# A batch's scatter sent in two parts during the following slot, with two row buffers

## The chip, the cores and the metric

The kernel runs on one core of a Trainium2 chip. The metric is the device time in microseconds of one execution, as the median of several runs. Engines are TensorE (PE; its weight loads are PEld), VectorE (DVE), ScalarE (ACT), GpSimd (POOL) and SyncE (SP, which here only starts DMAs).

## What is computed

Eight batches of 1024 tokens with 29 features are embedded to 128 values, a class token is put in front, and two attention layers of 8 heads follow, each with a layer norm and a residual. Then comes a mixture of 64 experts: each token goes to its two best experts, as long as the expert's capacity of 512 rows lasts.

```python
h = _L0_tok_ref(x, L0_tok_W)                                   # embedding + positions
h = concatenate([cls_tok, h])                                  # 1025 tokens
h = h + _L0_attn_ref(_layernorm(h), ...)                       # layer 0
# layer 1 and the experts:
x = x + attn(layernorm(x, ln1)) @ wo
x2 = layernorm(x, ln2_g, ln2_b)
probs = softmax(x2 @ wr)
gate_v, gate_i = top_k(probs, 2)
pos = rank of the token within its expert;  keep = pos < C
buf[ef, posc] += x2 * keep
h = gelu(buf @ w1 + b1);  y = h @ w2 + b2
out = x + sum over k of y[ef, posc] * gate * keep
```

## The kernel before

Five engine programs are written out by hand and tied by semaphores. After a prologue come **sixteen slots**, one for each attention layer of each batch, then a tail that routes the last batch, then the experts in pairs, then the sum of the shares.

Slot n = 4 * pair + k. k = 0 and 1 are layer 0 of the pair's two batches, k = 2 and 3 are layer 1 of the same two. A slot has 8 heads (h) of 8 chunks (c); step t = 8 h + c. In each step TensorE computes two blocks of row maxima (three heads ahead), two blocks of scores and one of values; VectorE reduces the maxima (line 1090), ScalarE takes the exponentials (line 1011). The other work of a slot, finishing the previous slot and preparing the next, is put between the steps by the table `STEP` (`EARLY` for k = 1 and 2): for instance `o1` and the statistics `stat0a` to `stat0c` at steps 7 to 9, embedding `e0`, `e1` at 14 and 15, the first normalisation `n1` of ScalarE (line 927) at 13 for k = 1 and 2 and at 22 otherwise.

Slots k = 3 and k = 0 also route a batch (batch 2 * pair, or 2 * pair - 1): its rows `x2` go through TensorE at steps 40 to 46, the expert choice is made on VectorE, and the slot numbers `sidx` and gates are ready at steps 60 and 61 (`routb`, `routc`). `routb` waits for `x2f`, which says that the scatter of the batch before has landed, as it overwrites `sidx` and the columns behind `x2`.

GpSimd works in the order of `pool_slot` (line 1668). At head 0 stands the class share of head 2 (line 1620, it waits for ScalarE's `class_exp`, line 909, at step 3 of each head), then the norms: `norm_both` for k = 1 and 2, `norm_last`, `norm_next` and `expert_input` for k = 3 and 0. All of these wait for VectorE's statistics. `norm_last` writes `x2` and adds the residual (line 1555), which frees the buffer `hb` that VectorE's `e0` writes; TensorE's `e1` matmuls (line 629) come behind that. At the slot's end, for k = 3 and 0, stands the scatter: 9 chunks times 2 experts, 18 indirect DMAs of 128 rows (16 for chunk 0) from `x2w` to `slots_in`, and a wait until all have landed. There is one row buffer, `x2w`, for all batches but the last; `x2z` serves the last one in the tail.

`slots` (line 366) runs slot 0, then a loop three times over k = 1, 2, 3 and the next pair's 0, then slots 13 to 15. The loop's jump back thus lies after slots 4 and 8, and the loop is left after slot 12. GpSimd also fills `shares` with zeros by three DMAs in each loop slot (line 1682).

SyncE issues 14 DMAs for each pair of heads (`stack`, line 416): those for heads 0 and 1 of the next slot follow step 32 (`k1`), and are first read at step 40.

Of the kernel before, what the change touches and what calls it, by code (L numbers as in the profile page):

```python
# [16 lines left out]
P = 128  # L17
# [19 lines left out]
def later(n):  # L37
# [150 lines left out]
def build(nc, x, cls_tok, pe, tokW, wq1, wk1, wv1, bq1, bk1, bv1, wo1, bo1,  # L188
# [3 lines left out]
    with ctx:  # L192
# [85 lines left out]
        x2 = x2w[:, :, 0:D]  # L278
        x2z = sb("x2z", [P, NT, ROW])
        xz = x2z[:, :, 0:D]  # L280
        lg = sb("lg", [P, NT, E])
        mv = sb("mv", [P, NT, 8])
        mi = sb("mi", [P, NT, 8], U32)
# [82 lines left out]
        def slots(eng, slot):  # L366

            slot(Slot(0, 0, prev=False))
            with eng.Fori(0, B // 2 - 1) as r:
                for k in (1, 2, 3):  # L370
                    slot(Slot(r, k))
                slot(Slot(r + 1, 0))
            for k in (1, 2, 3):
                slot(Slot(B // 2 - 1, k, nxt=k < 3, done=True))

        def chain(eng, name, links, count):
# [158 lines left out]
        def _(pe_):  # L535
# [169 lines left out]
            def route(z, name):  # L705

                b = 2 * z.pair if z.k == 3 else 2 * z.pair - 1
                turn(z, name)
                x = Turn(z, name)
                psX, x4 = x.all, x.x4  # L710
                if name in ("xa", "xb"):
                    if name == "xa":
                        pe_.wait_ge(s["x2"], b + 1)
                    for c in range(4):
                        mm = pe_.transpose(x4[:, c, :], x2[:, (1 if name == "xa" else 5) + c, :], ident[:, :])
                elif name == "xc":
                    mm = pe_.transpose(psX[:, 0:P], x2[:, 0, :], ident[:, :])
                elif name == "lga":
                    for c in range(NC):
                        mm = pe_.matmul(psX[:, c * E:(c + 1) * E], ctxT[:, 1 + c, :], wrt[:, :], start=True, stop=True)  # L720
                elif name == "lgb":
                    mm = pe_.matmul(psX[:, 0:E], ctxT[:, 0, :], wrt[:, :], start=True, stop=True)
                elif name in ("posa", "posb"):
                    if name == "posa":
                        pe_.wait_ge(s["oh"], b + 1)
                    for i, c in enumerate(range(1, NT) if name == "posa" else (0,)):
                        o = psX[:, i * E:(i + 1) * E]
                        pe_.matmul(o, lower[:, :], ohs[:, c, :], start=True, stop=False)
                        mm = pe_.matmul(o, ones_bf[:, :], run[:, c, :], start=False, stop=True)
                mm.then_inc(s["xfull"], 1)  # L730
# [335 lines left out]
        def _(dve):  # L1066
# [153 lines left out]
            def route(z, name, link):  # L1220
# [31 lines left out]
                elif name == "routa":  # L1252
                    link(dve.tensor_scalar(keep[:, :, :], pk[:, :, :], float(CAP), None, ALU.is_lt))

                    for k in range(TOPK):
                        dve.tensor_tensor(rt[:, 2 + k, :], keep[:, k, :], valid[:, :], ALU.mult)
                        ins = dve.scalar_tensor_tensor(rt[:, 4 + k, :], e1[:, k, :], float(CAP), pk[:, k, :],
                                                       ALU.mult, ALU.add)
                    link(ins)
                    for k in range(TOPK):  # L1260
                        ins = dve.tensor_scalar(rt[:, 8 + k, :], rt[:, 2 + k, :], -OUT_OF_BOUNDS,
                                                OUT_OF_BOUNDS - CAP, ALU.mult, ALU.add)
                    link(ins)
                elif name == "routb":
                    dve.wait_ge(s["x2f"], b + 1)
                    for k in range(TOPK):
                        ins = dve.tensor_tensor(sidx[:, :, k], rt[:, 4 + k, :], rt[:, 8 + k, :], ALU.add)
                    ins.then_inc(s["sidx"], 1)
                    dve.wait_ge(s["tok"], b + 1)
                    dve.tensor_copy(x2w[:, :, D], token[:, :])  # L1270
                    dve.tensor_copy(x2w[:, :, D + 3], e1[:, 0, :])
                elif name == "routc":

                    dve.wait_ge(s["ge"], b + 1)
                    link(dve.tensor_scalar(rt[:, 2, :], rt[:, 1, :], 1.0, None, ALU.add))
                    link(dve.reciprocal(rt[:, 3, :], rt[:, 2, :]))
                    dve.wait_ge(s["sidx"], b + 1)
                    link(dve.tensor_tensor(rt[:, 4, :], rt[:, 3, :], rt[:, 1, :], ALU.mult))
                    for k in range(TOPK):
                        ins = dve.tensor_tensor(x2w[:, :, D + 1 + k], rt[:, 3 + k, :], keep[:, k, :], ALU.mult)  # L1280
                    ins.then_inc(s["gated"], 1)
                    dve.wait_ge(s["gated"], b + 1)
                    dve.tensor_scalar(token[:, :], token[:, :], float(TOK), None, ALU.add).then_inc(s["tok"], 1)
# [101 lines left out]
            def scaled(lo, hi):  # L1385
                for c in range(lo, hi):
# [138 lines left out]
        def _(pool):  # L1525
# [77 lines left out]
            def norm_last(z):  # L1603

                w = (z.k - 1) % 2
                norm(2 * z.n, G[:, w], x2[:, :, :], hb[:, w])

            def expert_input(z):
                b = 2 * z.pair if z.k == 3 else 2 * z.pair - 1
                pool.wait_ge(s["ln"], 2 * z.n + 1)  # L1610
                pool.tensor_tensor(x2[:, :, :], x2[:, :, :], g2[:, :].unsqueeze(1).broadcast_to([P, NT, D]),
                                   ALU.mult).then_inc(s["x2g"], 1)
                pool.wait_ge(s["x2g"], b + 1)
                pool.tensor_tensor(x2[:, :, :], x2[:, :, :], c2[:, :].unsqueeze(1).broadcast_to([P, NT, D]),
                                   ALU.add).then_inc(s["x2"], 1)

            def class_share(n, w, h):
# [23 lines left out]
            def scatter(b, rows=x2w, some=range(NT), first=True, last=True, residual=False):  # L1641
# [6 lines left out]
                for c in some:  # L1648
                    rows_of = slice(0, P if c else CLS_ROWS)
                    for k in range(TOPK):  # L1650
                        pool.indirect_dma_start(  # L1651
                            out=slots_in, out_offset=bass.IndirectOffsetOnAxis(ap=sidx[rows_of, c, k:k + 1], axis=0),
                            in_=rows[rows_of, c, :], in_offset=None, bounds_check=last_slot,
                            oob_is_err=False).then_inc(s["scat"], 16)
                if residual:
                    pool.wait_ge(s["lx"], 2)
                    pool.tensor_tensor(G[:, 1], G[:, 1], hb[:, 1], ALU.add).then_inc(s["res"], 1)
                if last:
                    pool.wait_ge(s["scat"], 16 * NT * TOPK * b + 16 * NT * TOPK)
                    pool.sem_inc(s["x2f"], 1)  # L1660

            def clear_slots(lo, hi):

# [4 lines left out]
            def pool_slot(z):  # L1668
                n = z.n
                w = z.k % 2  # L1670
                for h in range(H):
                    if h + 2 < H:
                        class_share(n, w, h + 2)
                    elif z.nxt:
# [3 lines left out]
                        rest = E - CLEARED_0 - CLEARED_1  # L1678
                        clear_slots(E - rest + h * rest // H, E - rest + (h + 1) * rest // H)
                    if z.prev and z.nxt and 2 <= h < 2 + CLEAR and not z.done:  # L1680
                        at = (CLEAR * (z.n - 1) + h - 2) * CAP
                        pool.dma_start(shares[bass.ds(at, CAP), :].rearrange("(p c) d -> p (c d)", p=P),
                                       zero[:, 0:SC * D]).then_inc(s["blank"], 16)
                    if h == 0 and z.k in (1, 2):
# [4 lines left out]
                        norm_next(z)  # L1689
                    if h == 0 and z.prev and z.k in (3, 0):  # L1690
                        expert_input(z)
                    if h == 4 and z.prev and z.k in (3, 0):
                        running(2 * z.pair if z.k == 3 else 2 * z.pair - 1)
                        ranks(2 * z.pair if z.k == 3 else 2 * z.pair - 1, z.turn("posb"))
                if not z.prev:
                    pool.wait_ge(s["zeroed"], 16 * E)
                if z.prev and z.k in (3, 0):
                    if z.nxt:
                        scatter(2 * z.pair if z.k == 3 else 2 * z.pair - 1)
                    else:  # L1700
                        scatter(B - 2, some=range(5), last=False)
                    if z.k == 0:
                        for i in range(2):
                            pool.wait_ge(s["resd%d" % i], 16 * z.pair)

            pool.wait_ge(s["x"], 16)
            clear_slots(0, CLEARED_0)
# [4 lines left out]
            slots(pool, pool_slot)  # L1712
            pool.wait_ge(s["lvar"], 1)
            pool.tensor_tensor(sm[:, 4, :], sm[:, 0, :], consts[:, 0, :], ALU.pow).then_inc(s["lpow"], 1)
            scatter(B - 2, some=range(5, NT), first=False)
            scatter(B - 1, x2z, some=range(NT - 2), last=False)
            pool.sem_inc(s["near"], 1)
            scatter(B - 1, x2z, some=range(NT - 2, NT), first=False, residual=True)
            def send(e, i):
                pool.wait_ge(s["yo"], e + 3)  # L1720
                pool.wait_ge(s["tick"], e + (B + 1))
# [74 lines left out]
```

## Time and profile before

| | |
|---|---|
| Runs | 2530.29, 2542.85, 2538.53 us, median 2538.53 |
| Profiled execution | 2538.92 us, span of the core 2537.2 us |
| Mean granted TensorE clock | 0.944 of full speed |
| Busy | PE 92%, DVE 75%, ACT 62%, PEld 51%, POOL 33% |
| GpSimd's scatter (line 1651) | 144 DMAs, 126 of them from `x2w` |

Full speed of TensorE's clock is 2.4 GHz, the other level 1.2 GHz; a granted clock between 0.5 and 1 is a mean over a stretch with both. A row of the timeline holds the start in us, the duration in us, the engine, the line, the operation, what it writes and reads, how often, and in brackets the engine's idle time just before it and what ended that. A row of the windows view holds the stretch A:B in us from the span's start, its length, then the busy time and the count of PE, PEld, DVE, ACT and POOL, then the granted clock, the mean busy share of the DMA queues, and the GB/s that they moved.

### The profile page before, as it was taken

What the parts mean: (1) busy time and instruction counts of PE and PEld (TensorE: products, weight loads), DVE (VectorE), ACT (ScalarE), POOL (GpSimd) and SP (SyncE); (2) the same over time, 40 slices, a digit from 0 to 9 for tenths busy, and PEclk for the clock granted to TensorE, in tenths of its full rate; (3) what the DMA queues carried; (4) which work ended last, traced back from release to release, by engine and by line L of the source; (5) the groups of instructions that cost most, each with busy time, mean ns of one, the idle gap of its engine ahead of it and who ended that gap; (6) DMA issues with size and microseconds to landing.
All of it is one profiled execution on the core that took longest, in us unless ns stands there. A gap on an engine that the chain in (4) does not pass through costs nothing. (4 is left out here: it accounts for less than half of the span.)

```text
span 2537.2 us, 58022 instructions
## 1 busy us (share of the span) xinstructions
PE 2329.8 (92%) x18253; PEld 1286.1 (51%) x18253; DVE 1903.5 (75%) x3602; ACT 1574.9 (62%) x3212; POOL 826.9 (33%) x1142
## 2 busy tenths in 40 slices
PE   7899999998899999998999999989999499999992
PEld 3334444443444444443444444434444299999992
DVE  2778788887878887877888888878895355656655
ACT  1277777776677777676787767767777043443430
POOL 4032020425230212525010325230122545565652
PEclk8699999999999999898999999999999799999996
DMA  5332213131312112121202131212111244443446
GB/s 168 68 103 71 52 24 53 34 56 36 55 31 44 39 39 48 40 47 30 52 19 52 32 57 30 52 22 40 29 24 29 69 122 125 125 135 122 139 129 229
DMA packets 116550, 169.32 MB, mean 67 GB/s; under 512 B 32231, under 2 KB 68203, under 8 KB 116288
## 3 DMA queue, kind: packets, MB, share of 16 engines
q1 hardware_dynamic: 95488, 130.37, 22.5%
q0 software_dynamic: 20800, 35.67, 4.3%
q8 instruction: 139, 2.28, 0.4%
q14 instruction: 123, 1.01, 0.1%
HBM read 70.61 MB, written 60.04 MB: 51 GB/s over the span
## 5 line engine op out<-in xcount | busy, mean ns | idle before, releaser
L1090 DVE TENSOR_REDUCE mxu<-ps 128x1 f32<-128x1024 f32 x1024 | 1237.9, 1218 | 192.3 <-PE ps L569 182.8
L1011 ACT ACTIVATE pr<-ps 128x512 f32<-128x512 f32 x2048 | 1108.1, 594 | 354.5 <-PE ps L596 330.6
L596 PE MATMUL ps<-qst,kst 64*128 64x512 f32 x2048 | 802.8, 469 | 21.0 <-ACT pr L1011 16.9
L569 PE MATMUL ps<-kst,qst 64*128 64x512 f32 x2048 | 791.2, 467 | 25.5 <-DVE mxu L1090 20.1
L606 PE MATMUL psV<-pr,vt 128*32 128x256 f32 x8192 | 677.2, 403 | 0.1
L569 PEld LDWEIGHTS ps<-kst,qst 64*128 64x128 f32 x2048 | 321.9, 194 | 331.7 <-DVE mxu L1090 155.4
L596 PEld LDWEIGHTS ps<-qst,kst 64*128 64x128 f32 x2048 | 332.5, 191 | 49.6 <-ACT pr L1011 31.2
L606 PEld LDWEIGHTS psV<-pr,vt 128*32 128x32 f32 x8192 | 163.8, 109 | 361.0 <-issue 261.9
L1620 POOL TENSOR_TENSOR Ut<-vcb,Ut 128x128 f32<-128x128 f32 x128 | 52.9, 417 | 844.5 <-ACT Ut L909 829.0
L1724 POOL DMA_INDIRECT shares<-hb,oidx x256 | 257.3, 1005 | 83.9 <-issue 83.6
L882 PE MATMUL ps<-ctxT,pr 128*128 128x128 f32 x2048 | 240.0, 276 | 0.3 <-DMA ctxT<-in_w 0.2
L882 PEld LDWEIGHTS ps<-ctxT,pr 128*128 128x128 f32 x2048 | 235.8, 192 | 3.2 <-DMA ctxT<-in_w 1.0
L1061 ACT ACT_TABLE_LOAD x32 | 41.1, 1283 | 299.0 <-PE ps L874 299.0
L1464 DVE CAST kh<-ps 128x512 fp32r<-128x512 f32 x64 | 44.0, 688 | 199.5 <-PE ps L864 199.3
L1061 ACT ACTIVATE pr<-ps,b1t 128x512 f32<-128x512 f32 x256 | 155.5, 696 | 0.7
L1651 POOL DMA_INDIRECT slots_in<-x2w,sidx x126 | 123.7, 982 | 40.0 <-issue 40.0
L872 PE MATMUL ps<-kh,qh 128*128 128x512 f32 x256 | 116.1, 454 | 6.5 <-DVE ql L1470 5.1
L873 PE MATMUL ps<-kh,ql 128*128 128x512 f32 x256 | 102.6, 401 | 0.0
L874 PE MATMUL ps<-kl,qh 128*128 128x512 f32 x256 | 102.3, 399 | 0.0
L872 PEld LDWEIGHTS ps<-kh,qh 128*128 128x128 f32 x256 | 79.6, 311 | 16.6 <-ACT pr L1061 16.0
L1627 POOL TENSOR_TENSOR ohs<-oh 128x576 bf16<-128x576 f32 x7 | 9.9, 1415 | 218.7 <-DVE oh L1245 218.7
L873 PEld LDWEIGHTS ps<-kh,ql 128*128 128x128 f32 x256 | 80.9, 316 | 0.2
(315 smaller groups left out, 2622.2 us busy)
## 6 DMA issues: line engine op xcount, KB each, us to landing
slots_in<-zero POOLq DMA_DIRECT2D x64, 264.0 KB, 3.9
N<-slots_in SPq DMA_DIRECT2D x64, 264.0 KB, 2.7
qst<-qh SPq DMA_DIRECT2D x256, 64.0 KB
kst<-kh SPq DMA_DIRECT2D x256, 64.0 KB
nT<-in_w SPq DMA_DIRECT2D x64, 256.0 KB, 2.9
ctxT<-in_w SPq DMA_DIRECT2D x64, 256.0 KB, 3.6
shares<-zero POOLq DMA_DIRECT2D x36, 256.0 KB, 2.4
qst<-ql SPq DMA_DIRECT2D x128, 64.0 KB
```

The lines of the kernel that those rows point to most:

```text
L569: pe_.matmul(ps[:, BANKS + 2 * (t % 2) + i, :], qst[half, h // 2, c * P:(c + 1) * P], kst[half, h // 2, 512 * i:512 * i + 512], start=True ...
L596: pe_.matmul(ps[:, z.bank((t, i)), :], kst[half, h // 2, c * P:(c + 1) * P], qst[half, h // 2, 512 * i:512 * i + 512], start=True, stop=Tr ...
L606: mm = pe_.matmul(psV[32 * j:32 * j + 32, 0:256], vt[:, w, c, h, :], pr[:, t % 4, 256 * j:256 * j + 256], start=(c == 0), stop=(c == NC - 1))
L872: pe_.matmul(ps[:, f, :], w1h[i][:, f:F:FC], xh[i], start=True, stop=False)
L873: pe_.matmul(ps[:, f, :], w1l[i][:, f:F:FC], xh[i], start=False, stop=False)
L874: pe_.matmul(ps[:, f, :], w1h[i][:, f:F:FC], xl[i], start=False, stop=True).then_inc(s["hp"], 1)
L882: mm = pe_.matmul(ps[:, 4 + i, c * P:(c + 1) * P], hid[i][:, f, c * P:(c + 1) * P], w2t[i][:, f, :], start=(f == 0), stop=(f == FC - 1))
L1011: act.activation(pr[:, t % 4, 512 * i:512 * i + 512], ps[:, z.bank((t, i)), :], ACT.Exp, scale=SCALE).then_inc(s["exp"], 1)
L1061: act.activation(hid[i][:, f, :], ps[:, f, :], ACT.Gelu_apprx_tanh, bias=b1t[:, f, bass.ds(e, 1)]).then_inc(s["gl"], 1)
L1090: dve.tensor_reduce(mxu[:, w, h, c, 0:1], ps[:, first:first + 2, :].rearrange("p b s -> p (b s)"), AX_X, ALU.max).then_inc(s["p1u"], 1)
L1651: pool.indirect_dma_start(out=slots_in, out_offset=bass.IndirectOffsetOnAxis(ap=sidx[rows_of, c, k:k + 1], axis=0), in_=rows[rows_of, c, : ...
L1724: pool.indirect_dma_start(out=shares, out_offset=bass.IndirectOffsetOnAxis(ap=oidx[:, i, c:c + 1], axis=0), in_=yout[i][:, c, :], in_offse ...
```

## The change

The scatter of a batch leaves the end of its own slot. Its first four chunks (8 DMAs) are issued at the beginning of the following slot, the other five (10 DMAs) at head 2 of that slot for k = 0 and at head 1 for k = 1, and the landing is awaited at head 4. So that rows stay in place while the next batch is normalised, slots k = 3 use `x2w` and slots k = 0 use `x2z`. The loop over slots now goes over k = 2, 3, 0, 1, with slots 0 and 1 ahead of it and 14 and 15 behind, and the zero DMAs start at slot 2.

```diff
+FIRST_CHUNKS = 4
+        rows = {3: x2w, 0: x2z}
         def slots(eng, slot):
             slot(Slot(0, 0, prev=False))
+            slot(Slot(0, 1, done=True))
             with eng.Fori(0, B // 2 - 1) as r:
-                for k in (1, 2, 3):
+                for k in (2, 3):
                     slot(Slot(r, k))
-                slot(Slot(r + 1, 0))
-            for k in (1, 2, 3):
+                for k in (0, 1):
+                    slot(Slot(r + 1, k))
+            for k in (2, 3):
                 slot(Slot(B // 2 - 1, k, nxt=k < 3, done=True))
...
-                        mm = pe_.transpose(x4[:, c, :], x2[:, (1 if name == "xa" else 5) + c, :], ident[:, :])
+                        mm = pe_.transpose(x4[:, c, :], rows[z.k][:, (1 if name == "xa" else 5) + c, 0:D], ident[:, :])
...
-                    dve.tensor_copy(x2w[:, :, D], token[:, :])
-                    dve.tensor_copy(x2w[:, :, D + 3], e1[:, 0, :])
+                    dve.tensor_copy(rows[z.k][:, :, D], token[:, :])
+                    dve.tensor_copy(rows[z.k][:, :, D + 3], e1[:, 0, :])
...
+            dve.wait_ge(s["x2f"], B - 1)
             scaled(0, 5)
             scaled(5, NT)
...
-                norm(2 * z.n, G[:, w], x2[:, :, :], hb[:, w])
+                norm(2 * z.n, G[:, w], rows[z.k][:, :, 0:D], hb[:, w])
...
-                if last:
-                    pool.wait_ge(s["scat"], 16 * NT * TOPK * b + 16 * NT * TOPK)
-                    pool.sem_inc(s["x2f"], 1)
+
+            def landed(b):
+                pool.wait_ge(s["scat"], 16 * NT * TOPK * b + 16 * NT * TOPK)
+                pool.sem_inc(s["x2f"], 1)
...
+                late = z.prev and z.k in (0, 1) and not (z.done and z.k == 1)
+                b, source = (2 * z.pair - 2, x2w) if z.k == 0 else (2 * z.pair - 1, x2z)
                 for h in range(H):
+                    if h == 0 and late:
+                        scatter(b, source, some=range(FIRST_CHUNKS))
                     if h + 2 < H:
                         class_share(n, w, h + 2)
...
-                        at = (CLEAR * (z.n - 1) + h - 2) * CAP
+                        at = (CLEAR * (z.n - 2) + h - 2) * CAP
...
                     if h == 0 and z.prev and z.k in (3, 0):
                         expert_input(z)
+                    if h == 2 - z.k and late:
+                        scatter(b, source, some=range(FIRST_CHUNKS, NT), first=False)
+                    if h == 4 and late:
+                        landed(b)
...
-                if z.prev and z.k in (3, 0):
-                    if z.nxt:
-                        scatter(2 * z.pair if z.k == 3 else 2 * z.pair - 1)
-                    else:
-                        scatter(B - 2, some=range(5), last=False)
-                    if z.k == 0:
-                        for i in range(2):
-                            pool.wait_ge(s["resd%d" % i], 16 * z.pair)
+                if not z.nxt:
+                    scatter(B - 2, x2w, some=range(5))
+                if z.prev and z.k == 0:
+                    for i in range(2):
+                        pool.wait_ge(s["resd%d" % i], 16 * z.pair)
...
-            scatter(B - 2, some=range(5, NT), first=False)
-            scatter(B - 1, x2z, some=range(NT - 2), last=False)
+            scatter(B - 2, x2w, some=range(5, NT), first=False)
+            landed(B - 2)
+            scatter(B - 1, x2z, some=range(NT - 2))
             pool.sem_inc(s["near"], 1)
             scatter(B - 1, x2z, some=range(NT - 2, NT), first=False, residual=True)
+            landed(B - 1)
```

## Rows read from the trace of the kernel before

**Rows 1.** Windows view, head 1's mark to head 2's, slots 1, 5, 9, 13.

```profile
239.39:252.56 13.17, 12.76 (x108) 5.51 (x106) 11.33 (x16) 11.52 (x27) 9.73 (x13) 1.00 0.01 2
713.10:731.08 17.98, 14.07 (x108) 5.71 (x106) 12.12 (x16) 11.78 (x27) 10.86 (x18) 0.81 0.01 2
1192.86:1211.04 18.18, 14.64 (x107) 5.54 (x106) 12.06 (x15) 11.94 (x28) 10.86 (x18) 0.81 0.01 2
1662.58:1682.44 19.86, 14.41 (x107) 5.55 (x106) 12.11 (x15) 11.91 (x28) 12.56 (x20) 0.83 0.01 2
```

**Rows 2.** Windows view, the same heads of slots 3, 7, 4, 8, 12.

```profile
457.84:473.06 15.22, 14.27 (x117) 6.24 (x115) 14.72 (x27) 9.33 (x21) 9.56 (x10) 0.89 0.14 41
936.27:952.93 16.66, 15.71 (x117) 6.75 (x115) 15.11 (x27) 9.42 (x20) 9.87 (x12) 0.80 0.12 37
580.49:601.52 21.03, 16.30 (x117) 7.50 (x115) 13.85 (x27) 9.42 (x20) 12.63 (x18) 0.76 0.12 37
1063.12:1080.53 17.41, 15.58 (x117) 7.26 (x115) 14.16 (x27) 9.32 (x21) 10.79 (x15) 0.80 0.11 35
1537.69:1555.03 17.34, 15.52 (x117) 7.26 (x115) 14.15 (x27) 9.33 (x20) 10.85 (x15) 0.80 0.12 35
```

**Rows 3.** Timeline of GpSimd: slot 1, the scatter after slot 3, that after slot 4.

```profile
238.41 0.21 POOL L1574 TENSOR_TENSOR sm<-st 128x9 f32<-128x9 f32 x1 [12.58 <-DVE st L1126]
...
559.62 0.98 POOL L1651 DMA_INDIRECT slots_in<-x2w,sidx  x1 [0.62 <-issue]
...
583.99 0.41 POOL L1620 TENSOR_TENSOR Ut<-vcb,Ut 128x128 f32<-128x128 f32 x1 [1.58 <-DMA slots_in<-x2w,sidx]
...
688.37 0.96 POOL L1651 DMA_INDIRECT slots_in<-x2w,sidx  x1 [0.53 <-issue]
...
710.03 0.97 POOL L1651 DMA_INDIRECT slots_in<-x2w,sidx  x1 [0.30 <-issue]
715.37 0.41 POOL L1620 TENSOR_TENSOR Ut<-vcb,Ut 128x128 f32<-128x128 f32 x1 [4.37 <-issue]
715.75 0.21 POOL L1574 TENSOR_TENSOR sm<-st 128x9 f32<-128x9 f32 x1
```

**Rows 4.** Timeline of ScalarE in slots 1 and 5, of TensorE in 3 and 4.

```profile
243.42 0.49 ACT L927 ACTIVATE N<-hb,sm 128x128 f32<-128x128 f32 x1 [0.88 <-POOL sm L1586]
...
720.62 0.49 ACT L927 ACTIVATE N<-hb,sm 128x128 f32<-128x128 f32 x1 [4.37 <-POOL sm L1586]
...
465.09 1.12 PE L629 MATMUL ps<-tokw,xT 29*128 29x128 f32 x8 [0.95 <-DVE hb L1161]
...
591.53 2.04 PE L629 MATMUL ps<-tokw,xT 29*128 29x128 f32 x8 [4.73 <-DVE hb L1161]
```

**Rows 5.** TensorE behind slot 4's jump; windows of last heads, slots 4, 8, 11, 12, 5.

```profile
691.19 0.49 PE L569 MATMUL ps<-kst,qst 64*128 64x512 f32 x1 [2.52 <-issue]
...
679.22:698.79 19.57, 14.71 (x124) 6.04 (x123) 15.20 (x44) 9.58 (x22) 8.59 (x11) 0.91 0.35 61
1158.15:1178.61 20.46, 17.00 (x125) 7.02 (x124) 15.40 (x44) 9.70 (x22) 9.37 (x11) 0.75 0.32 58
1505.06:1523.47 18.41, 15.82 (x125) 6.56 (x124) 15.34 (x44) 9.69 (x21) 7.68 (x10) 0.81 0.28 54
1632.64:1648.35 15.71, 14.10 (x125) 6.31 (x124) 15.04 (x44) 9.41 (x22) 5.63 (x8) 0.89 0.21 37
799.20:812.16 12.96, 12.84 (x125) 6.16 (x124) 12.12 (x26) 9.30 (x22) 0.42 (x1) 1.00 0.19 33
```

**Rows 6.** Slot 4: a stack DMA in SyncE's timeline; window from head 4's mark.

```profile
636.97 0.59 SPq L427 DMA_DIRECT2D kst<-kl  x1
...
632.96:648.77 15.81, 15.81 (x131) 8.31 (x129) 11.71 (x22) 10.21 (x22) 1.00 (x2) 0.89 0.58 102
```

**Rows 7.** Windows view, head 0's mark to head 1's, slot 3 and slot 4.

```profile
443.61:457.84 14.23, 13.96 (x125) 6.99 (x123) 12.40 (x23) 10.22 (x23) 1.32 (x7) 1.00 0.17 29
566.28:580.49 14.21, 13.94 (x125) 6.99 (x122) 12.42 (x23) 10.21 (x22) 10.86 (x12) 1.00 0.31 78
```

More of the change, by code:

```diff
@@ L714, in route @@
                     for c in range(4):
-                        mm = pe_.transpose(x4[:, c, :], x2[:, (1 if name == "xa" else 5) + c, :], ident[:, :])
+                        mm = pe_.transpose(x4[:, c, :], rows[z.k][:, (1 if name == "xa" else 5) + c, 0:D], ident[:, :])
                 elif name == "xc":
-                    mm = pe_.transpose(psX[:, 0:P], x2[:, 0, :], ident[:, :])
+                    mm = pe_.transpose(psX[:, 0:P], rows[z.k][:, 0, 0:D], ident[:, :])
                 elif name == "lga":
@@ L1279, in route @@
                     for k in range(TOPK):
-                        ins = dve.tensor_tensor(x2w[:, :, D + 1 + k], rt[:, 3 + k, :], keep[:, k, :], ALU.mult)
+                        ins = dve.tensor_tensor(rows[z.k][:, :, D + 1 + k], rt[:, 3 + k, :], keep[:, k, :], ALU.mult)
                     ins.then_inc(s["gated"], 1)
@@ L1605, in norm_last @@
                 w = (z.k - 1) % 2
-                norm(2 * z.n, G[:, w], x2[:, :, :], hb[:, w])
+                norm(2 * z.n, G[:, w], rows[z.k][:, :, 0:D], hb[:, w])
             def expert_input(z):
                 b = 2 * z.pair if z.k == 3 else 2 * z.pair - 1
+                here = rows[z.k][:, :, 0:D]
                 pool.wait_ge(s["ln"], 2 * z.n + 1)
-                pool.tensor_tensor(x2[:, :, :], x2[:, :, :], g2[:, :].unsqueeze(1).broadcast_to([P, NT, D]),
+                pool.tensor_tensor(here, here, g2[:, :].unsqueeze(1).broadcast_to([P, NT, D]),
                                    ALU.mult).then_inc(s["x2g"], 1)
                 pool.wait_ge(s["x2g"], b + 1)
-                pool.tensor_tensor(x2[:, :, :], x2[:, :, :], c2[:, :].unsqueeze(1).broadcast_to([P, NT, D]),
+                pool.tensor_tensor(here, here, c2[:, :].unsqueeze(1).broadcast_to([P, NT, D]),
                                    ALU.add).then_inc(s["x2"], 1)
@@ L1639, in ranks, with scatter @@
                 ins.then_inc(s["ohp"], 1)
-            def scatter(b, rows=x2w, some=range(NT), first=True, last=True, residual=False):
+            def scatter(b, source, some=range(NT), first=True, residual=False):
                 if first:
@@ L1652, in scatter @@
                             out=slots_in, out_offset=bass.IndirectOffsetOnAxis(ap=sidx[rows_of, c, k:k + 1], axis=0),
-                            in_=rows[rows_of, c, :], in_offset=None, bounds_check=last_slot,
+                            in_=source[rows_of, c, :], in_offset=None, bounds_check=last_slot,
                             oob_is_err=False).then_inc(s["scat"], 16)
```

## The prediction

> **What bounds the kernel now.** I read the page first: TensorE is busy for 92% of the span, so the sixteen attention slots run at TensorE's pace, and what GpSimd does matters only where TensorE, ScalarE or VectorE waits for it. The list of waits names two places outside the steady pattern: ScalarE's first normalisation (line 927) waiting for GpSimd's `norm_both`, and TensorE's second embedding group (line 629) waiting for VectorE. I then cut the attention stage with the windows view at ScalarE's sixteen times eight `class_exp` instructions (line 909, step 3 of each head, below "the mark"), so that equal heads of different slots stand beside each other. A head is named by its two marks: h1 to h2 is the stretch from the mark of head 1 to that of head 2.
>
> Slots k = 1. In slot 1, which follows no scatter, h1 to h2 takes 13.17 us; in slots 5, 9 and 13, which do follow one, it takes 17.98, 18.18 and 19.86 us, with a granted clock of 0.81 to 0.83 in place of 1.00 [rows 1]. The timeline shows why. Without a scatter `norm_both` starts at 238.41, 1.0 us before its slot's h1 mark (239.39), and it waited for VectorE's statistics: that is its due time. In slot 5 the scatter issues 18 DMAs from 688.37 to 710.03 (one every (710.03 - 688.37) / 17 = 1.27 us), GpSimd then waits for the landing, and the next class share comes only at 715.37, followed by `norm_both` at 715.75 [rows 3]. Due was 713.10 - 1.0 = 712.1, so it is 3.6 us late. ScalarE's idle time ahead of line 927 grows from 0.88 to 4.37 us [rows 4].
>
> Slots k = 0. Here the scatter of slot 3 runs from 559.62, its landing is awaited until 583.99 [rows 3], and `norm_last` follows it, due at 580.49 - 1.0 = 579.5 and so some 4.9 us late, since it starts right behind the class share of 583.99 (0.41 us). Its residual sum (line 1555) sets free the buffer that VectorE's embedding writes; TensorE's second embedding group waits 4.73 us for that, against 0.95 us in slot 3, which has no scatter ahead of it [rows 3, 4]. In h1 to h2 this is 21.03, 17.41 and 17.34 us in slots 4, 8 and 12 against 15.22 us in slot 3 (slot 11 is the same) and 16.66 in slot 7 [rows 2].
>
> **The change, part by part.** The sum is made against the profiled execution's own 2538.92 us, 0.4 us above the median of the runs.
>
> *First part of the scatter, 4 chunks, 8 DMAs, at head 0.* It waits for the same two semaphores and starts where all 18 started, since only the head of the next slot stands between. Its last DMA ends 7 x 1.27 + 0.97 = 9.9 us after the first: at 569.5 in slot 4 (due 579.5), at 698.3 in slot 5 (due 712.1). Slack of 10 us or more: both norms start on time. What is late next is what slots 1 and 3 show, VectorE's statistics, so I take their heads as the value after. k = 1: (17.98 + 18.18 + 19.86) - 3 x 13.17 = **-16.5 us**. k = 0: 55.78 now; after, two like slot 3 and one like slot 7, 47.1: **-8.7 us**, with -10.1 (three like slot 3) and -5.8 (three like slot 7) as its ends.
>
> *Second part, 10 DMAs, 12.7 us of GpSimd.* In k = 0 it stands at head 2, behind `norm_next`, `expert_input` and class share 4, which share a queue and are therefore not moved; behind it stand the later blank DMAs and class share 5, which is read at step 52, after the mark at 648.77 [rows 6]. In k = 1 it stands at head 1 behind `norm_both` and class share 3, and ahead of class share 4, which is read at step 44, more than two heads later. Hidden in both, so **0**. If the cover were gone it would cost what it overhangs, at most 12.7 us a slot. Its transfers meet SyncE's stack DMAs in k = 0: the last for the first pair of heads is issued at 636.97, and its first reader, step 40, comes 5/8 of 15.81 us after 632.96, at 642.9 [rows 6]. That leaves 5.9 us for a landing, and scatter traffic raised the DMA share of an h0 to h1 stretch only from 0.17 to 0.31 of 14.2 us, 2 us of all queues together [rows 7]. I take 0; upper end 2 us a slot.
>
> *Landing awaited at head 4.* Issued two heads earlier it has long come; behind the wait stand `running` and `ranks`, which wait for VectorE later still. The one consumer of `x2f` is VectorE's step 60. **0**. The second row buffer removes the reason for the early wait, and adds no instruction. VectorE's new wait in the tail is for batch 5's landing, a slot and more before: 0. The blank DMAs start one slot later and end one slot later, far ahead of the wait for them: 0.
>
> *The loop turn.* Before, the jump back lies between k = 0 and k = 1, after slots 4 and 8. There TensorE stood 2.52 us on "issue" and h7 to h0' took 19.57 and 20.46 us, against 15.71 in slot 12, where the loop is left, and 18.41 in slot 11 [rows 5]. The three such heads now sum to 55.74. Without a jump I take the middle of 15.71 and 18.41, 17.06, three times: 51.2, **-4.6 us**, ends -8.6 and -0.5. The jump appears between k = 1 and k = 2, after slots 5 and 9, where h7 to h0' took 12.96 us at clock 1.00 [rows 5]. Its price there has no row. Lower bound: the 2.52 us of idle TensorE; upper bound 20.46 - 12.96 = 7.5 us, all that the dearest old turn shows. I take the mean of 19.57 - 15.71 and 20.46 - 15.71, 4.3 us, since those compare two stretches of one kind: **+8.6 us** for two, ends +5.0 and +15.0. GpSimd and ScalarE pay theirs too, but neither has work due at that place.
>
> *Sum:* 2538.9 - 16.5 - 8.7 - 4.6 + 8.6 = 2517.7; against the median, **2517.5 us**, 0.8% less. After the attention stage nothing changes, and it starts when the last slot ends, so the gain should carry through.
>
> **Rivals.**
> (1) *The turn is dear at its new place and no cheaper at the old one.* For it: low-clock stretches come and go in equal heads (0.75 to 0.91 in rows 5) and could sit there anyway. -16.5 - 5.8 - 0.5 + 15.0 = -7.8, so 2530.7; within 0.5%.
> (2) *All low clocks go with the stalls:* -16.5 - 10.1 - 8.6 + 5.0 = -30.2, so 2508.3. For it: slots 1 and 3 show 1.00 and 0.89 where the stalled ones show 0.76 to 0.83 [rows 1, 2].
> (3) *Slower: GpSimd's descriptor work and VectorE block each other in the new place.* The six second parts stand in heads where VectorE is dense (about 0.8 busy). If each of 10 DMAs held VectorE up for its 0.97 us there, a part costs 0.8 x 9.7 = 7.8 us, six cost 47 us: 2564. It decides for slower from 21.2 / 6 = 3.5 us a part. Against it: with ten of the old scatter's DMAs beside it h0 to h1 took 14.21 us with VectorE 12.42 busy, without them 14.23 and 12.40 [rows 7]. The Trainium skill (SBUF — State Buffer, Who interferes with whom) names such a lock: VectorE copies in their two-port mode, or operations with two SBUF inputs, and GpSimd keep each other out for a whole instruction, reductions never. By that rule the few small VectorE copies could hold up descriptors and the 1.2 us maxima could not, which agrees with the row.
> (4) *The change doesn't do what it says:* GpSimd is not what both stalls wait for, they stay, and only the jump moves: -4.6 + 8.6 = +4.0, so 2542.5. Against it: both idle times name the chain, and the lateness of 3.6 and 4.9 us fits their growth by 3.5 and 3.8 us.
>
> **How the numbers follow.** Forecast 0.65, (1) 0.14, (2) 0.13, (3) 0.04, (4) 0.04. The forecast's own range is 2512 to 2524. Reaching to (1) and (2): 2507 to 2531, which also takes in the spread of the runs shown, some 6 us either way. A measurement of this kernel tells about 0.5%, 12.7 us, from no change, so faster means below 2525.8: most of the forecast (0.60), (2) (0.13), a few hundredths of (1): 0.76. Slower: (3), some of (4): 0.05. The rest, 0.19, within.
>
> **What would show it.** Right: in slots 5, 9, 13 `norm_both` starts 1.0 us before the h1 mark, behind a wait for VectorE, and h1 to h2 is near 13.2; in slots 4, 8, 12 it is 15.2 to 16.7 and the embedding wait near 0.95; GpSimd issues 8 DMAs, later 10, and finds the landing done; "issue" idle on TensorE lies after slots 5 and 9. Wrong: h7 to h0' of slots 5 and 9 over 20 us; the heads that hold the second parts (h3 to h4 in k = 0, h2 to h3 in k = 1) longer than before; or TensorE waiting for `stk0` at head 5 of k = 0.

## The result and the profile after

| | before | after |
|---|---|---|
| Median of the runs beside each other | 2534.66 us (2530.29 to 2542.85) | 2509.79 us (2507.45 to 2510.88) |
| Ratio, 95% interval | | 0.9895 (0.9874 to 0.9916) |
| Profiled execution, span | 2538.92, 2537.2 us | 2508.84, 2507.1 us |
| Mean granted TensorE clock | 0.944 | 0.955 |

The kernel is faster by 1.05%, some 27 us by the ratio; forecast were 21 us and 2517.5 us. The measured time lies inside the wide range of 2507 to 2531, which reaches to the rivals, and below the forecast's own range of 2512 to 2524. The instructions are the same (18253 matmuls, 3602 on VectorE, 1142 on GpSimd), line numbers have moved by 4 to 6 (909 is now 913, 927 is 931, 1651 is 1657).

The windows view of the kernel after, head 1's mark to head 2's: slots 5 and 9 (k = 1), then 4 and 8 (k = 0). They answer to [rows 1, 2].

```profile
704.43:717.59 13.16, 12.75 (x108) 5.53 (x106) 11.31 (x16) 11.51 (x27) 11.81 (x15) 1.00 0.02 4
1170.24:1183.40 13.16, 12.75 (x108) 5.51 (x106) 11.33 (x16) 11.51 (x27) 11.81 (x15) 1.00 0.02 4
...
578.58:595.28 16.70, 15.75 (x117) 7.28 (x115) 14.79 (x27) 9.40 (x20) 9.55 (x10) 0.80 0.13 38
1047.59:1062.79 15.20, 14.25 (x117) 6.42 (x115) 14.64 (x27) 9.41 (x20) 9.56 (x10) 0.89 0.14 42
```

In slots 5 and 9, 17.98 and 18.18 us have become 13.16; in slots 4 and 8, 21.03 and 17.41 have become 16.70 and 15.20. Slot 13 has 13.16 us too, slot 12 has 15.18. GpSimd's timeline of the kernel after says why; it answers to [rows 3]: first the last DMA of the first part in slot 4 and `norm_last`, then in slot 5 the first part, `norm_both`, and the second part with the class share behind it.

```profile
564.00 0.97 POOL L1657 DMA_INDIRECT slots_in<-x2w,sidx  x1 [0.30 <-issue]
565.00 0.42 POOL L1626 TENSOR_TENSOR Ut<-vcb,Ut 128x128 f32<-128x128 f32 x1
577.61 0.21 POOL L1551 TENSOR_TENSOR sm<-st 128x9 f32<-128x9 f32 x1 [12.19 <-DVE st L1130]
...
692.36 0.97 POOL L1657 DMA_INDIRECT slots_in<-x2z,sidx  x1 [0.30 <-issue]
693.35 0.43 POOL L1626 TENSOR_TENSOR Ut<-vcb,Ut 128x128 f32<-128x128 f32 x1
703.46 0.21 POOL L1579 TENSOR_TENSOR sm<-st 128x9 f32<-128x9 f32 x1 [9.68 <-DVE st L1130]
...
726.74 0.97 POOL L1657 DMA_INDIRECT slots_in<-x2z,sidx  x1 [0.30 <-issue]
727.72 0.44 POOL L1626 TENSOR_TENSOR Ut<-vcb,Ut 128x128 f32<-128x128 f32 x1
```

Both norms now start 1.0 us before their h1 mark (577.61 against 578.58, 703.46 against 704.43), after GpSimd has been idle for 12.19 and 9.68 us waiting for VectorE. The stalls behind them are back at the size of slots 1 and 3, in the timelines of ScalarE and TensorE of the kernel after (before: 4.37 and 4.73 us [rows 4]):

```profile
708.47 0.49 ACT L931 ACTIVATE N<-hb,sm 128x128 f32<-128x128 f32 x1 [0.88 <-POOL sm L1591]
...
585.84 1.83 PE L633 MATMUL ps<-tokw,xT 29*128 29x128 f32 x8 [0.95 <-DVE hb L1165]
```

The jump has moved and is dearer. The timeline of TensorE after, behind slot 5, and windows of the last heads: slots 4 and 8, which now don't jump, and 5 and 9, which do; they answer to [rows 5].

```profile
794.82 0.79 PE L573 MATMUL ps<-kst,qst 64*128 64x512 f32 x1 [2.17 <-issue]
...
674.25:690.16 15.91, 13.32 (x125) 5.90 (x124) 15.15 (x44) 9.38 (x21) 5.72 (x8) 1.00 0.22 43
1140.07:1155.98 15.91, 13.32 (x125) 5.91 (x124) 15.15 (x44) 9.40 (x21) 5.72 (x8) 1.00 0.23 41
785.63:803.50 17.87, 15.58 (x125) 6.80 (x124) 12.04 (x26) 9.60 (x22) 0.42 (x1) 0.81 0.29 50
1250.29:1267.93 17.64, 15.42 (x124) 6.75 (x123) 12.01 (x26) 9.59 (x22) 0.42 (x1) 0.81 0.29 52
```

The heads that hold the second parts are about as long as before. Windows of the kernel before, h3 to h4 of slot 4 and h2 to h3 of slot 5:

```profile
615.28:632.96 17.68, 15.41 (x108) 5.60 (x106) 14.29 (x18) 11.68 (x25) 9.04 (x8) 1.00 0.17 45
731.08:746.13 15.05, 14.46 (x108) 5.42 (x105) 11.17 (x16) 12.43 (x28) 1.10 (x2) 1.00 0.06 20
```

and of the kernel after:

```profile
609.13:626.81 17.68, 15.42 (x108) 5.59 (x106) 14.26 (x18) 11.67 (x26) 15.16 (x14) 1.00 0.21 51
717.59:732.64 15.05, 14.46 (x108) 5.41 (x105) 11.30 (x17) 12.42 (x27) 8.78 (x10) 1.00 0.13 40
```

GpSimd's busy time rises by 6 and 8 us in them and VectorE's stays within 0.13 us. In slot 13 the head is 0.3 us longer than before (15.05 against 14.74), but it is so in the run turn_only too. One VectorE instruction does pay. It lies in the next head, h4 to h5, of slots 4, 8 and 12, beside the last DMA of the second part. VectorE's and GpSimd's timelines of slot 4 after, then the same VectorE instruction in the run seven_chunks, where the second part is over by then:

```profile
629.39 1.17 DVE L1173 TENSOR_SCALAR bd<-headmask,qkc 128x8 f32<-128x8 f32 x1
629.10 0.97 POOL L1657 DMA_INDIRECT slots_in<-x2w,sidx  x1 [0.30 <-issue]
...
630.43 0.23 DVE L1173 TENSOR_SCALAR bd<-headmask,qkc 128x8 f32<-128x8 f32 x1
```

It takes some 1.17 us in place of 0.23 in all three slots, in both traces of the changed kernel. In slots 8 and 12 that costs nothing: the head is 15.69 and 15.63 us long, and 15.64 and 15.67 in seven_chunks. In slot 4 the head's clock differs between the two (0.80 against 0.89), so that they can't be compared there. The 130 reductions of maxima that meet a scatter DMA in the attention slots take at most 1.23 us, as do those that meet none.

### The profile page after: what moved, and what is told of

Its sections match the earlier page's. It is cut to its first block and busy times, and to the rows that moved or that the text cites. A ratio compares the mean times of both kernels' runs of the same rounds, so it can differ in the third digit from the quotient of the medians.

```text
span 2507.1 us, 58018 instructions
## 1 busy us (share of the span) xinstructions
PE 2314.1 (92%) x18253; PEld 1282.5 (51%) x18253; DVE 1904.9 (76%) x3602; ACT 1573.8 (63%) x3212; POOL 826.7 (33%) x1142
## 5 line engine op out<-in xcount | busy, mean ns | idle before, releaser
L573 PE MATMUL ps<-kst,qst 64*128 64x512 f32 x2048 | 781.0, 461 | 29.2 <-DVE mxu L1094 21.9
L600 PE MATMUL ps<-qst,kst 64*128 64x512 f32 x2048 | 792.3, 463 | 9.4 <-ACT pr L1015 5.2
L610 PE MATMUL psV<-pr,vt 128*32 128x256 f32 x8192 | 668.6, 399 | 0.1
L600 PEld LDWEIGHTS ps<-qst,kst 64*128 64x128 f32 x2048 | 328.4, 189 | 40.3 <-ACT pr L1015 21.1
L878 PEld LDWEIGHTS ps<-kl,qh 128*128 128x128 f32 x256 | 79.8, 312 | 0.4
```

Of the source, the lines that this page charges most:

```text
L573: pe_.matmul(ps[:, BANKS + 2 * (t % 2) + i, :], qst[half, h // 2, c * P:(c + 1) * P], kst[half, h // 2, 512 * i:512 * i + 512], start=True ...
L600: pe_.matmul(ps[:, z.bank((t, i)), :], kst[half, h // 2, c * P:(c + 1) * P], qst[half, h // 2, 512 * i:512 * i + 512], start=True, stop=Tr ...
L610: mm = pe_.matmul(psV[32 * j:32 * j + 32, 0:256], vt[:, w, c, h, :], pr[:, t % 4, 256 * j:256 * j + 256], start=(c == 0), stop=(c == NC - 1))
L878: pe_.matmul(ps[:, f, :], w1h[i][:, f:F:FC], xl[i], start=False, stop=True).then_inc(s["hp"], 1)
```

## The seams: a better unit than the head

The experiments made me read the traces by **seams**: h7 to h0' of a slot plus h1 to h2 of the next (h0 to h1 between them is 14.2 us in all traces). Each term is the sum of two rows of the windows view; three seams of each kind are added up, and terms and sums are rounded each for itself.

| us | k=3 to 0: 3-4, 7-8, 11-12 | k=0 to 1: 4-5, 8-9, 12-13 | k=1 to 2: 5-6, 9-10, 13-14 |
|---|---|---|---|
| before | 36.9 + 35.9 + 35.7 = 108.6 | 37.6 + 38.6 + 35.6 = 111.8 | 26.1 + 26.2 + 25.9 = 78.2 |
| before, second trace | 37.1 + 35.7 + 36.7 = 109.5 | 38.5 + 38.4 + 35.6 = 112.6 | 78.2 |
| turn_only | 36.9 + 35.7 + 35.5 = 108.0 | 37.0 + 35.9 + 35.7 = 108.7 | 31.5 + 30.8 + 26.1 = 88.4 |
| before_unrolled | 37.0 + 36.9 + 36.0 = 109.9 | 35.4 + 35.5 + 35.7 = 106.6 | 78.1 |
| late_k1_only | 35.6 + 37.8 + 35.7 = 109.1 | 29.1 + 29.1 + 31.6 = 89.7 | 88.4 |
| late_k0_only | 31.1 + 31.1 + 31.1 = 93.3 | 35.4 + 35.5 + 35.7 = 106.7 | 87.0 |
| one_part | 34.7 + 34.5 + 34.6 = 103.8 | 33.6 + 33.7 + 33.7 = 101.0 | 87.2 |
| after | 35.2 + 31.1 + 31.1 = 97.4 | 29.1 + 29.1 + 29.1 = 87.2 | 31.0 + 30.8 + 26.1 = 87.9 |
| unrolled | 32.4 + 31.0 + 31.0 = 94.3 | 28.9 + 28.9 + 30.4 = 88.2 | 78.3 |

## The experiments

Each ratio is to the kernel before, in runs beside it. The medians of the kernel before beside which they stand are 2535.6 us (turn_only, late_k1_only, late_k0_only, after_again), 2534.5 us (one_part, seven_chunks, unrolled, unrolled_embed_later) and 2534.2 us (landed_at_once, before_unrolled, before_again).

**turn_only.** Only the loop is turned, on the kernel before.

```diff
             slot(Slot(0, 0, prev=False))
+            slot(Slot(0, 1, done=True))
             with eng.Fori(0, B // 2 - 1) as r:
-                for k in (1, 2, 3):
+                for k in (2, 3):
                     slot(Slot(r, k))
-                slot(Slot(r + 1, 0))
+                for k in (0, 1):
+                    slot(Slot(r + 1, k))
```

> The loop goes over k = 2, 3, 0, 1 as after the change, the scatter and the single row buffer stay as before. Theory (the gain is the two GpSimd stalls, the turn of the loop is moved and costs about the same): h7 to h0' of k = 0 falls to about 15.9 us (three times, -8.0 us), that of slots 5 and 9 rises from 13.0 to about 17.8 (+9.6 us), and since the jump no longer holds the other engines up while GpSimd scatters, the stall in slots 5 and 9 grows to that of slot 13 (h1 to h2 19.9 us instead of 18.0, +3.6 us): in all +5 us, ratio 1.002. Rival (a good part of the gain is the new place of the jump): -5 us or more, ratio 0.998 or less.

Ratio 1.0013 (0.9995 to 1.0031), median 2540.1. The turn alone gains nothing: 1.000 lies in the interval. All of the gain is the scatter's. The windows of slots 7 and 8 (h7 to h0', h1 to h2), then 8 and 9, in this kernel:

```profile
1033.23:1049.15 15.92, 13.34 (x125) 5.90 (x124) 15.17 (x44) 9.40 (x22) 5.81 (x8) 1.00 0.24 49
1063.37:1083.13 19.76, 15.34 (x117) 7.25 (x115) 13.43 (x27) 9.32 (x21) 12.25 (x17) 0.83 0.11 34
...
1159.29:1175.21 15.92, 13.45 (x125) 6.00 (x124) 15.16 (x44) 9.39 (x21) 5.84 (x8) 1.00 0.22 42
1189.48:1209.47 19.99, 14.85 (x107) 5.67 (x106) 11.96 (x15) 12.11 (x27) 12.37 (x20) 0.74 0.01 2
```

In slot 8 the stalled head is 19.76 us, though its scatter, its norms and its place are those of the kernel before, where it was 17.41 [rows 2]. What differs is the head ahead of it, 15.92 us here at clock 1.00, and in the kernel before 18.51 us at 0.82:

```profile
1030.39:1048.90 18.51, 15.93 (x125) 6.56 (x124) 15.34 (x44) 9.69 (x22) 7.79 (x10) 0.82 0.30 57
```

The seam is 35.7 here and 35.9 there. What delays TensorE alone while the scatter runs shortens the stall at its end. (In slots 4 and 5, h7 to h0' and h1 to h2 have 18.5 + 18.6 us, where 15.9 + 19.9 was expected: other parts, and a sum that is 1.1 to 1.3 us longer than in the other two seams. There GpSimd waited 3.3 us for the landing, in the other two 1.6 and 1.5.)

**late_k1_only.** The changed kernel, but the scatter of slots k = 3 stays at their end.

```diff
-                late = z.prev and z.k in (0, 1) and not (z.done and z.k == 1)
+                late = z.prev and z.k == 1 and not (z.done and z.k == 1)
...
                 if not z.nxt:
                     scatter(B - 2, x2w, some=range(5))
+                elif z.k == 3:
+                    scatter(2 * z.pair, x2w)
+                    landed(2 * z.pair)
```

> As after the change, but the scatter of slots k = 3 stays whole at its slot's end, with its landing awaited there; only that of slots k = 0 goes in two parts into k = 1. Theory: h1 to h2 of slots 5, 9, 13 is 13.2 us (-16.5 us), that of slots 4, 8, 12 keeps its stall (17.3 to 21.0), the turn adds 1.6: -15 us, ratio 0.994. Rival (the two stalls are one: removing either moves the other): the gain here is either nearly the whole 25 us or under 8 us.

Ratio 0.9951 (0.9930 to 0.9972), median 2524.7: 12 us by the ratio where 15 were expected.

**late_k0_only.** The same for the other scatter.

```diff
-                late = z.prev and z.k in (0, 1) and not (z.done and z.k == 1)
+                late = z.prev and z.k == 0
...
+                if z.prev and z.k == 0:
+                    scatter(2 * z.pair - 1, x2z)
+                    landed(2 * z.pair - 1)
```

> As after the change, but the scatter of slots k = 0 stays whole at its slot's end, with its landing awaited there; only that of slots k = 3 goes in two parts into k = 0. Theory: h1 to h2 of slots 4, 8, 12 falls to 15.2 to 16.7 us (-8.7 us), that of slots 5, 9, 13 is 19.9 us as in slot 13 before (+3.6), the turn adds 1.6: -3.5 us, ratio 0.9985. Rival (the two stalls are one): as above, nearly 25 us or nothing at all.

Ratio 0.9949 (0.9929 to 0.9968), median 2524.1: 13 us by the ratio where 3.5 were expected. In the seams each edit removes one kind of stall and leaves the other as it was (93.3 beside 106.7, 109.1 beside 89.7; turn_only, with both, has 108.0 and 108.7), so the two stalls are independent within 2 us, and the rival falls. My price of the k = 0 stall was too small: against turn_only its three seams fall by 14.7 us (108.0 to 93.3), those of k = 1 by 19.0 (108.7 to 89.7). By the ratios both are worth about 0.6% against turn_only.

**after_again.** The changed kernel unchanged.

> The changed kernel once more, for a second trace of it. Theory (some 10 us of the difference between the two traces sit in heads that the change doesn't touch and are low-clock stretches that fall by chance): ratio 0.990 again, h1 to h2 and h7 to h0' as in the first trace within 0.3 us wherever the clock is the same, but the heads with a clock below 1.00 in slots 0 to 4 change. Rival (the pattern of the clock belongs to the program): the same heads have the same clock.

Ratio 0.9874 (0.9847 to 0.9900), median 2505.4. All seams but one are those of the first trace within 0.2 us; one of the jump is 31.9 in place of 30.8. The heads with a clock below 1.00 are the same ones in both traces in slots 1 to 8, 11 and 12, but in slots 0, 9, 10, 13 and 14 some differ. So neither theory holds in full: the pattern is largely repeated from one execution to the next and still shifts here and there.

**one_part.** All 18 DMAs in the first part.

```diff
-FIRST_CHUNKS = 4
+FIRST_CHUNKS = 9
```

> The changed kernel with all 9 chunks (18 DMAs) in the first part; the landing is still awaited at head 4 and the two row buffers stay. Theory (what the norms waited for was GpSimd's issue time, 18 x 1.27 us, and on top of it the wait for the landing): the last DMA ends 22.6 us after the first, the norms were due 19.9 us after it, so they start about 3 us late in six slots, h1 to h2 near 17 to 18 us in place of 13.2 and 15.2, and the time lies between both kernels: +14 to +20 us against the changed kernel, ratio to before 0.995 to 0.998. Rival (the landing alone was in the way, not the issue): as the changed kernel, ratio 0.988 to 0.990.

Ratio 0.9971 (0.9954 to 0.9987), median 2529.3: 21 us slower than seven_chunks beside it, a little over what was expected. GpSimd's timeline in slot 8, whose h1 mark is at 1052.06:

```profile
1052.76 0.97 POOL L1657 DMA_INDIRECT slots_in<-x2w,sidx  x1 [0.30 <-issue]
1053.75 0.43 POOL L1626 TENSOR_TENSOR Ut<-vcb,Ut 128x128 f32<-128x128 f32 x1
1054.12 0.22 POOL L1551 TENSOR_TENSOR sm<-st 128x9 f32<-128x9 f32 x1
```

`norm_last` was due at 1051.1 and starts 3.0 us late, with no wait in between. A seam with the whole stall and neither a jump nor a low clock in its first part is 35.7 us (turn_only, slots 7 and 8). Of the k = 0 seam's excess over 31.1 us, 3.4 of 4.6 us are still there, of the k = 1 seam's over 29.1, 4.6 of 6.6. In such a seam the scatter's issue time is thus the larger part of the stall and the awaited landing the rest. In slots 5 and 9 of the kernel before it was not so: there the last DMA ended at 711.00 and 1190.08 us, ahead of the due times 712.1 and 1191.9, and what stood between it and the class share (4.37 and 4.70 us) made the norm late.

**seven_chunks.** 14 DMAs in the first part.

```diff
-FIRST_CHUNKS = 4
+FIRST_CHUNKS = 7
```

> The changed kernel with 7 chunks (14 DMAs) in the first part. Theory: they end 13 x 1.27 + 0.97 = 17.5 us after the first, 2.4 us ahead of the due time, so both norms are on time and nothing changes against 4 chunks, ratio 0.988 to 0.990. Rival (part one costs in proportion to its DMAs, by its queue or its traffic): 3/5 of what 9 chunks cost, +8 us or more, ratio 0.992 or more.

Ratio 0.9886 (0.9862 to 0.9911), median 2508.1, seams 97.3 and 87.3 where the change has 97.4 and 87.2. The cost is not in proportion to the DMAs of the first part: 14 are free, 18 bring back 21 us. The cuts after 4 and after 7 chunks, which both end before the due time, cost the same.

**landed_at_once.** The landing is awaited right behind the second part.

```diff
                         scatter(b, source, some=range(FIRST_CHUNKS, NT), first=False)
-                    if h == 4 and late:
-                        landed(b)
+                        landed(b)
```

> The changed kernel with the landing awaited right behind the second part (head 2 for k = 0, head 1 for k = 1) in place of head 4. Theory (nothing stands behind it that is due soon): no change against the changed kernel, ratio 0.987 to 0.990. Rival (the later landing is part of the gain): +5 us or more, ratio 0.991 or more.

Ratio 0.9900 (0.9880 to 0.9919), median 2508.8: the place of that wait is free as well.

**unrolled.** The changed kernel with its loop over slots written out.

```diff
-            with eng.Fori(0, B // 2 - 1) as r:
+            for r in range(B // 2 - 1):
```

> The changed kernel with the loop over slots written out, so that no engine jumps in the attention stage. Theory (each jump costs 4.8 us at its new place, h7 to h0' 17.7 against 12.9 us): -9.6 us against the changed kernel, about 2499, ratio to before 0.986, and h7 to h0' of slots 5 and 9 at 12.9. Rival (a program twice as long pays as much for fetching instructions elsewhere): no change, ratio 0.989.

Ratio 0.9825 (0.9798 to 0.9851), median 2494.7, 11 to 15 us below the changed kernel's two medians and 13 us below seven_chunks, which ran beside it. The last heads of slots 5 and 9:

```profile
782.82:795.71 12.89, 12.72 (x125) 6.04 (x124) 12.04 (x26) 9.31 (x22) 0.42 (x1) 1.00 0.19 31
1243.79:1256.68 12.89, 12.71 (x125) 6.04 (x124) 12.04 (x26) 9.31 (x21) 0.42 (x1) 1.00 0.19 32
```

The jump's 9.7 us are gone from the seams. This kernel beats both, and no other that I ran is as fast.

**before_unrolled.** The same edit in the kernel before.

> The kernel before, with only the loop over slots written out. The two loops that do jump show the jump's price in different company: behind the old one the scatter runs on. Theory (what delays TensorE while the scatter runs, a jump or a low-clock stretch, is paid for by the stall that ends with the scatter anyway): h7 to h0' plus h1 to h2 of the pairs of slots 4 and 5, 8 and 9 falls from 37.6 and 38.7 us to the 35.6 of slots 12 and 13, so -3 to -5 us, ratio 0.998 to 0.999. Rival (the old jump cost its 4 to 4.8 us in full, as forecast): -8 us or more, ratio 0.997 or less, and the stalls in slots 5 and 9 stay at 18.0.

Ratio 0.9960 (0.9946 to 0.9974), median 2525.7: 8 to 10 us, twice what I expected, and by the ratio inside the rival's bound. But the stalls did not stay: windows of the kernel, slots 4 and 5, then 8 and 9, h7 to h0' and h1 to h2.

```profile
675.07:690.92 15.85, 14.08 (x125) 6.31 (x124) 15.35 (x44) 9.40 (x21) 5.63 (x8) 0.89 0.21 40
705.15:724.70 19.55, 14.62 (x107) 5.54 (x106) 12.13 (x15) 11.92 (x27) 12.37 (x20) 0.83 0.01 2
...
1146.01:1161.84 15.83, 14.06 (x125) 6.21 (x124) 15.33 (x44) 9.41 (x22) 5.62 (x8) 0.89 0.20 36
1176.08:1195.77 19.69, 14.63 (x107) 5.55 (x106) 12.09 (x15) 11.91 (x28) 12.54 (x20) 0.83 0.01 2
```

h7 to h0' lost 3.7 and 4.6 us, and h1 to h2 gained 1.6 and 1.5 back (17.98 and 18.18 before). The two seams lost 5.3 us, 2.6 us for each jump, against 4.9 us each for the jumps between k = 1 and 2, which nothing hides.

What is left of the old jump is GpSimd's own. In the kernel before, GpSimd stood idle for 4.37 us between the last DMA and the class share in slot 5, put down to "issue" [rows 3], and 4.70 us in slot 9. Without the jump it is 1.49 and 1.46 us, and the landing ends it:

```profile
708.44 0.41 POOL L1620 TENSOR_TENSOR Ut<-vcb,Ut 128x128 f32<-128x128 f32 x1 [1.49 <-DMA slots_in<-x2w,sidx]
```

GpSimd jumps too, behind the scatter and ahead of the late norm, and loses some 3 us there (4.37 - 1.49 = 2.9, 4.70 - 1.46 = 3.2). That lies on the chain that ends the stall, while TensorE's jump lies beside it. So the seam pays GpSimd's jump and not TensorE's.

The spans of the two traces differ by 12.8 us, and the seams of k = 0 to 1 are 5.2 of them. The heads outside the seams are 14.2 us shorter, 10.6 of it in heads that have a low clock in one of the traces (20 such heads in the kernel before, 10 here); the seams of k = 3 to 0 take 1.3 us back and the part behind the last mark 4.7. These heads have no jump in either kernel; why they differ is open.

**before_again.** The kernel before once more.

> The kernel before once more, for a second trace. Theory: h7 to h0' of slot n plus h1 to h2 of slot n + 1 is 35.5 to 37 us where a scatter lies between and no jump, whatever the clock was in either; the two alone move by up to 2.7 us against each other. Rival (clock and stall add up): their sum moves as much as its parts.

One time, 2546.0 us. Slots 7 to 8 have 15.9 + 19.8 here and 18.5 + 17.4 in the first trace, 35.7 and 35.9 in sum, which is the theory. Slots 11 to 12 have 15.9 + 20.8 = 36.7, 1.0 more than in the first trace, so the sum moves a little as well, but less than its parts (2.5 and 3.5).

**unrolled_embed_later.** In unrolled, the embedding and its statistics one step later.

```diff
-    "e0": 14, "e1": 15, "stat1a": 16, "stat1b": 17, "stat1c": 18,
+    "e0": 15, "e1": 16, "stat1a": 17, "stat1b": 18, "stat1c": 19,
```

> As the run with the loop written out, and the embedding (e0, e1) and its statistics one step later, 15 to 19 in place of 14 to 18. Theory (the 0.95 us that TensorE's second embedding group still waits is the same chain over line 1555, only shorter): the wait is gone in six slots, h1 to h2 of k = 3 and 0 falls from 15.2 to about 14.2, partly by the low-clock stretch that follows it: -6 us against the run without it. Rival (norm_next is due at once behind it): GpSimd's and ScalarE's normalisation comes late at step 22 and gives the same back, +-2 us.

Ratio 0.9920 (0.9895 to 0.9944), median 2517.3: 23 us slower than unrolled. Both expectations missed; the rival had the late normalisation right, but not its size. ScalarE and TensorE in slot 4:

```profile
605.48 1.26 ACT L931 ACTIVATE N<-hb,sm 128x128 f32<-128x128 f32 x3 [1.48 <-POOL sm L1567]
607.27 0.50 PE L600 MATMUL ps<-qst,kst 64*128 64x512 f32 x1 [1.70 <-ACT pr L1015]
```

The wait was not removed: TensorE's second embedding group still waits 0.79 us for VectorE in all six slots, against 0.95 in unrolled. And `norm_next` is now late for step 22, where TensorE waits 1.6 to 1.7 us, and h2 to h3 rises from 13.8 us to between 15.3 and 17.2 in the six slots, 13.3 us in all. The hoped-for gain did not come: h1 to h2 of k = 0 and 3 is 15.2 to 16.9 us, not 14.2. Due times on that chain leave less than one step.

## Why the prediction was right or wrong

**Cause and due times: right.** GpSimd's scatter held the norms up, the first part ends 10 us and more ahead of them, and VectorE is the next late one, as in slots 1 and 3. The two half changes, the 7 and the 9 chunks show it; rival (4) is out.

**Second part, landing, contention at 0: right in time.** The heads that hold them are unchanged to 0.05 us (but for slot 13, as said above), seven_chunks and landed_at_once change nothing, and TensorE never waits for a stack DMA there. That the second row buffer costs nothing was argued; no run has it alone. Rival (3) named a mechanism that is there, but in small: three short VectorE instructions take 0.94 us more each beside a scatter DMA, without a longer head where the clock is the same, while the maxima, which are most of VectorE's time there, are not lengthened. By the Trainium skill (SBUF — State Buffer, Who interferes with whom) such reductions never take the port pair that VectorE and GpSimd share, and the trace agrees.

**The jump at its new place: right within its ends.** Forecast +8.6 us with ends 5.0 and 15.0; the seams of k = 1 to 2 rose by 9.7 (78.2 to 87.9). TensorE stands idle 2.17 and 2.08 us for it, and a low-clock stretch follows (0.81). The Trainium skill (Runtime: NRT & Kernel Launch, Instruction fetch mechanics) says that a taken branch whose target is outside the fetched pages stalls for a DMA; the "issue" idle is at the jumps and gone where the loop is written out.

**The sizes of the stalls and of the old jump: wrong, and this is the step that failed.** I valued heads one at a time. Taken so, h1 to h2 came out exactly (-16.5 and -8.7 us), but h7 to h0' did not: "Without a jump I take the middle of 15.71 and 18.41, 17.06" measured 15.9 three times, and I had not valued h7 to h0' of k = 3 at all, as the change doesn't touch it. But a scatter runs through it, and the stall at the scatter's end is the shorter the later the rest is. So a chance low-clock stretch or a jump of TensorE was half or wholly paid for by the stall, and the shorter stall heads (17.41 and 17.34 in slots 8 and 12) that I took as its price were stalls already paid for in part. In seams, k = 3 to 0 fell by 11.2 us where I had 8.7, outside the ends that I gave (5.8 to 10.1), and k = 0 to 1 by 24.5 where I had 16.5 + 4.6 = 21.1.

A second reading failed with it. "GpSimd then waits for the landing" took the whole 4.37 us ahead of the class share in slot 5 for the landing; some 3 of them were GpSimd's own jump. Moving the jumps away is worth some 3 us in the seams of k = 0 to 1 by turn_only (111.8 to 108.7) and 5.2 by before_unrolled (to 106.6). That the forecast had 4.6 for it is luck, as it was read from TensorE's heads, whose low clocks and jumps the stall hid.

**What adds up.** From slot 0's to slot 15's first mark the traces differ by 1755.1 - 1721.8 = 33.3 us: 11.2 + 24.5 - 9.7 = 26.0 in the seams, and 7.3 in all other heads, where I had 0. These others vary from build to build (1456.5 and 1455.7 us in the two traces before, 1446.4 to 1452.9 in the changed kernel and its two free variants, 1450.1 in turn_only, 1442.3 in before_unrolled). Of the 7.3 us, 5.7 lie in heads that have a low clock in one of the traces, and 1.0 in h6 to h7 of slots 4, 8 and 12 (14.6 to 14.2 us), which turn_only has as well; whether a part of the rest belongs to the change stays open. Behind the last mark 3.6 us are given back (the spans differ by 30.1). That is no cost of the change: this part is 667.9 us in the first trace before and 673.0 in the second, 671.5 and 671.3 in the two after. The medians differ by 25 to 30 us, which the 26.0 of the seams explains by itself.

**The rivals' times.** The result is close to the 2508.3 us of rival (2), but not by its way: the low-clock stretches of the k = 0 head and of the jump stayed (0.80 and 0.89, 0.81). What it had right is its end for the old jump's heads, 8.6 us against 8.0 measured.

## What to carry to other kernels

Value a stall together with all that runs beside the work it waits for, as one stretch from the start of that work to the end of the stall: inside it, jumps, clock drops and small delays of the waiting side are partly or wholly free, and a head with a short stall is no proof of a cheap one. A delay of the late engine itself is not free. A queue's long burst can be cut anywhere before the next due time on that queue: find the due time in a slot without the burst, count what fits, and put the rest behind it (8 and 14 DMAs free, 18 not). Once such a stall is removed, look at what it hid, since it has its full price then: here the loop's jump, 2.6 us under the stall and 4.9 us in the open, and writing the loop out brought 0.4% before the change and 0.5 to 0.7% after it.

## What had not been expected of the hardware

TensorE's clock drops are mostly repeated. Of the 125 heads, 21 and 24 have a clock below 1.00 in the two traces of the changed kernel, 19 of them the same; in the kernel before 32 and 30, 25 of them the same. Some have hardly any idle time ahead: h4 to h5 of slot 2 is at 0.86 in both traces after, with no idle time of TensorE over 0.45 us in it or in the head before. One such stretch added to an otherwise equal head costs 1.5 to 2.6 us (15.20 at 0.89 against 16.70 at 0.80; 15.91 at 1.00 against 18.48 at 0.82). That fits how equal programs here differ by several microseconds in heads which no edit touched. A late start of 3.0 us costs a seam 3.4 to 4.6 us, and a low clock goes with it: in k = 1 the late head runs at 0.81, the timely one at 1.00.

GpSimd's long instructions hold some VectorE instructions up, before and after the change alike, and its scatter DMAs do not hold up the same ones. The product `U<-Ux,rden` takes 0.28 us alone and at most 0.29 beside a scatter DMA, but 1.8 us beside GpSimd's long sum over the rows, and ends within 0.2 us of it (VectorE and GpSimd of the kernel before, slot 4):

```profile
620.32 1.83 DVE L1118 TENSOR_TENSOR U<-Ux,rden 128x128 f32<-128x128 f32 x1
619.36 2.64 POOL L1614 TENSOR_TENSOR x2w<-x2w,c 128x1152 f32<-128x1152 f32 x1
```

What these 1.5 us of VectorE cost the kernel was not tried.
